# The attention's row sums inverted on ScalarE (exp of minus ln) in place of VectorE's reciprocal

### What is the reference?

```python
def _L0_ffn_ref(x, ...):                       # H = 12 heads of D = 16
    h = _ln(x, ln1_g, ln1_b)
    q, k, v = jnp.split(h @ in_w.T + in_b, 3, axis=-1)
    ...
    scores = jnp.einsum('bqhd,bkhd->bhqk', q, k) / jnp.sqrt(jnp.float32(D))
    attn = jax.nn.softmax(scores, axis=-1)     # the row sums are divided out here
    ctx = jnp.einsum('bhqk,bkhd->bqhd', attn, v).reshape(B, N, E)
    x = x + ctx @ out_w.T + out_b
    x = x + jax.nn.gelu(x @ mlp_w1 + mlp_b1, approximate=False) @ mlp_w2 + mlp_b2
    xm = _ln(x, ln2_g, ln2_b)
    ...                                        # top-2 gates of 4 experts, comb
    for e in range(NEXP):
        he = jax.nn.gelu(xm @ exp_w1[e] + exp_b1[e], approximate=False)
        moe_out = moe_out + comb[..., e:e + 1] * (he @ exp_w2[e] + exp_b2[e])
    return x + moe_out
```

### Which lines change?

Two ScalarE operations, `Ln` from PSUM and `Exp` with a scale of minus one in place, write `inverse`; VectorE waits for them where it waited for TensorE and keeps its two multiplications. ScalarE's list gets four units `sum` (the places are in the diff), and these need the table that holds both exp and ln. All other units keep their order.

```diff
--- before.py
+++ after.py
@@ -166,9 +166,9 @@
         "A.tr A.z*3 B.tr A.xp A.dt*2 A.dtend A.dec*3 B.z*2 B.acc A.dec B.z A.dec*2 B.acc A.dec*4 B.acc B.xp A.dec "
         "B.dt*3 B.dtend A.dec*5 B.dec*5 A.wout*3 A.setup A.scale1 B.dec A.tr B.dec A.gu*2 B.dec A.gu*2 B.dec "
         "A.dn*3 B.dec*3 A.tr B.dec A.qp*3 B.dec*2 A.v*3 A.qk*12 B.dec A.v A.mt*2 A.S2*3 A.w1 A.S2 A.ctx A.S2*4 "
-        "A.ctx B.tr B.gu*4 A.tr A.m1*2 A.w1 A.m1*4 B.tr B.qp*3 B.qk*8 B.v B.qk*4 A.tr B.v*3 A.e1*5 A.gate A.e1*4 "
-        "B.mt A.e1 B.mt A.w1 B.S2*4 B.ctx B.S2*4 A.e1*3 B.ctx A.w1 A.e1*3 B.tr A.e1*2 B.m1*6 A.e1*2 B.w2*2 A.e1*4 "
-        "B.tr B.gate B.e1*9 B.w1 B.e1*3 B.w1 B.e1*6 B.w2 B.e1*3 B.w2 B.e1*3"),
+        "A.sum A.ctx B.tr A.sum B.gu*4 A.tr A.m1*2 A.w1 A.m1*4 B.tr B.qp*3 B.qk*8 B.v B.qk*4 A.tr B.v*3 A.e1*5 "
+        "A.gate A.e1*4 B.mt A.e1 B.mt A.w1 B.S2*4 B.ctx B.S2*4 A.e1*3 B.sum B.ctx A.w1 B.sum A.e1*3 B.tr A.e1*2 "
+        "B.m1*6 A.e1*2 B.w2*2 A.e1*4 B.tr B.gate B.e1*9 B.w1 B.e1*3 B.w1 B.e1*6 B.w2 B.e1*3 B.w2 B.e1*3"),
     DVE_: in_order(
         "A.conv A.norm A.scale B.conv B.norm A.z B.scale A.z*2 A.x1 B.x1 A.dt A.neg A.dt A.dtend A.bx A.rec A.bx "
         "B.z A.rec A.bx A.rec A.bx A.rec A.bx A.rec B.z*2 A.bx A.rec A.bx A.rec A.bx A.rec A.bx A.rec A.bx A.rec "
@@ -188,7 +188,7 @@
 
 TABLES = {"exp_and_others": {"exp", "tanh"}, "natural_log_exp_and_others": {"exp", "ln"}, "silu_and_others": {"silu", "tanh"},
           "gelu_and_others": {"gelu", "tanh"}}
-USES = {"z": {"tanh"}, "dtend": {"exp", "ln"}, "dec": {"exp"}, "gu": {"silu"}, "S2": {"exp"}, "m1": {"gelu"}, "gate": {"exp"},
+USES = {"z": {"tanh"}, "dtend": {"exp", "ln"}, "dec": {"exp"}, "gu": {"silu"}, "S2": {"exp"}, "sum": {"exp", "ln"}, "m1": {"gelu"}, "gate": {"exp"},
         "e1": {"gelu"}}
 
 
@@ -399,6 +399,7 @@
         s_nm, e_nm = signal("max_placed", GB), signal("max_added", GB)
         s_S2, e_S2 = signal("scoresT_done", 4 * GB), signal("exp_done", 4 * GB)
         s_cx, e_cx = signal("ctx_done", GB), signal("ctx_evac", GB)
+        s_inv = signal("row_sums_inverted", GB)
         s_sum, s_ctx = signal("row_sums_spread", GB), signal("ctx_divided", GB)
         s_ow, e_ow, s_x5b = signal("attn_out_done", NT), signal("attn_out_evac", NT), signal("x5_plus_bias", NT)
         s_m1, e_m1 = signal("mlp1_done", MM), signal("mlp1_evac", MM)
@@ -980,6 +981,14 @@
                     if g or k:
                         act.wait_ge(s_ctx.sem, s_ctx.at(g, k))
                     A(cs[:, :, :].rearrange("p a l -> p (a l)"), P[:, bank, 0:MC * L], ACT.Copy).then_inc(e_cx.sem, 1)
+                elif kind == "sum":
+
+                    act.wait_ge(s_sum.sem, s_sum.at(g, k + 1))
+                    if g or k:
+                        act.wait_ge(s_ctx.sem, s_ctx.at(g, k))
+                    v = inverse[:, :, :].rearrange("p a l -> p (a l)")
+                    chain.link(A(v, P[:, bank, 0:MC * L], ACT.Ln))
+                    A(v, v, ACT.Exp, scale=-1.0).then_inc(s_inv.sem, 1)
                 elif kind == "wout":
                     rows = TILES[k][1]
                     act.wait_ge(s_wo.sem, s_wo.at(g, k + 1))
@@ -1300,8 +1309,7 @@
                 elif kind == "sum":
                     if g and k == 0:
                         dve.wait_ge(s_ow.sem, s_ow.at(g - 1))
-                    dve.wait_ge(s_sum.sem, s_sum.at(g, k + 1))
-                    link(T.reciprocal(inverse[:, :, :], P[:, bank, 0:MC * L].rearrange("p (a l) -> p a l", l=L)))
+                    dve.wait_ge(s_inv.sem, s_inv.at(g, k + 1))
                     whole = SPLIT * (NT - 1)
                     halves_of = lambda v: v[:, :, 0:whole].rearrange("p a (c l) -> p a c l", c=NT - 1)
                     v = cxT[:, :, 0:GB * whole].rearrange("p a (c b l) -> p a c b l", c=NT - 1, b=GB)[:, :, :, k, :]
```

### What did one profiled run look like?

The page is one execution under the profiler, slowest core; times in us unless marked ns, Lnnn a source line. Parts: engine busy times, 40 slices in busy tenths (PEclk is TensorE's granted clock), DMA queues, the critical chain, the costliest instruction groups (busy, mean ns, idle before and its releaser), DMA issues.

```text
span 340.5 us, 4897 instructions; the slowest of 8 cores (335.7 to 340.5 us)
## 1 busy us (share of the span) xinstructions
PE 297.8 (87%) x1772; PEld 223.0 (66%) x1772; DVE 221.0 (65%) x394; ACT 175.0 (51%) x356; POOL 85.4 (25%) x71
## 2 busy tenths in 40 slices
PE   2897686745589999899899999999999999999996
PEld 2775432312246756555757787697888788979996
DVE  2527999999897999797556233676448004646851
ACT  1118747954356857603541262858462454567470
POOL 0152256545657456422300210200001002000000
PEclk9979789999997999789858999698999999999999
DMA  7931679852322342400000000002031200023131
GB/s 178 285 107 27 222 211 162 259 102 78 91 68 72 69 127 105 163 0 2 0 2 0 0 3 0 2 0 94 2 102 61 69 3 0 3 92 101 63 97 25
DMA packets 11587, 25.93 MB, mean 76 GB/s; under 512 B 1896, under 2 KB 4116, under 8 KB 11564
## 3 DMA queue, kind: packets, MB, share of 16 engines
q1 hardware_dynamic: 11352, 25.51, 26.6%
q10 hardware_dynamic: 212, 0.12, 0.1%
HBM read 25.12 MB, written 0.51 MB: 75 GB/s over the span
## 4 chain that ended last, share of the span: by engine, by line
PE 68%; DVE 21%; issue 3%; ACT 3%; DMA 2%; POOL 2%; SPq 0%; DVEq 0%; ACTq 0%; POOLq 0%
PE P L572 17%; DVE ring L1241 10%; PE P L647 8%; PE P L580 6%; PE P L581 6%; DVE P L1233 5%; PE P L793 2%; PE P L741 2%; PE P L816 2%; PE P L817 2%; PE P L818 2%; DMA pT<-in_patches 2%; PE P L794 2%; PE P L796 2%; PE P L795 2%
## 5 line engine op out<-in xcount | busy, mean ns | idle before, releaser
L647 PE MATMUL P<-ring,ident 128*128 128x462 f32 (+1 forms) x128 | 56.4, 573 | 18.0 <-POOL ring L1380 17.9
L1241 DVE TENSOR_TENSOR_SCAN ring<-abar,P 128x852 f32<-128x852 f32 x32 | 61.7, 1927 | 2.4 <-PE P L647 1.6
L826 ACT ACTIVATE abar<-dt,negA 128x282 f32<-128x282 f32 x96 | 42.8, 520 | 17.0 <-DVE ring L1241 15.2
L647 PEld LDWEIGHTS P<-ring,ident 128*128 128x128 f32 x128 | 24.0, 201 | 41.9 <-POOL ring L1380 27.5
L1380 POOL TENSOR_TENSOR ring<-ring,bc_early 128x846 f32<-128x846 f32 x16 | 29.2, 1828 | 33.5 <-DVE P L1233 33.5
L826 ACT ACTIVATE ge<-P,vec 128x282 f32<-128x282 f32 x48 | 23.9, 506 | 25.5 <-PE P L797 18.1
L1380 POOL TENSOR_TENSOR ring<-ring,bc 128x846 f32<-128x846 f32 x16 | 29.2, 1828 | 28.1 <-DVE P L1233 27.2
L572 PE MATMUL P<-ew,ge 128*128 128x192 f32 (+1 forms) x144 | 26.7, 340 | 0.0
L572 PEld LDWEIGHTS P<-ew,ge 128*128 128x128 f32 (+1 forms) x144 | 21.6, 170 | 3.1 <-issue 0.3
L1342 DVE SCALAR_TENSOR_TENSOR h0n<-P,comb,h0n 128x192 f32<-128x192 f32 (+1 forms) x24 | 9.7, 409 | 19.3 <-PE P L818 10.3
L1353 POOL TENSOR_TENSOR sm<-sm,half 128x6 f32<-128x6 f32 (+1 forms) x8 | 11.0, 1369 | 38.4 <-DVE sm L1043 22.4
(11 more groups left out here) (202 smaller groups left out, 669.9 us busy)
## 6 DMA issues: line engine op xcount, KB each, us to landing
ew<-in_ew SPq DMA_DIRECT2D x6, 768.0 KB, 5.1
bc_early<-state_rows SPq DMA_DIRECT2D x16, 282.0 KB, 5.3
bc<-state_rows SPq DMA_DIRECT2D x16, 282.0 KB, 5.5
ew<-in_ew SPq DMA_DIRECT2D x6, 576.0 KB, 4.1
w_mw<-in_mw SPq DMA_DIRECT2D x1, 768.0 KB
pT<-in_cw SPq DMA_DIRECT2D x2, 288.0 KB, 4.3
w_mw<-in_mw SPq DMA_DIRECT2D x1, 576.0 KB
w_wgf<-in_wgf SPq DMA_DIRECT2D x1, 512.0 KB, 6.7
```

The lines of the kernel that those rows point to most:

```text
L647: last = mm(P[:, bank + i, 0:MD * GB * (cols.stop - cols.start)], ident[:, :], h[:, :, cols], start=(k == 0), stop=(k == S - 1))
L826: return nc.scalar.activation(out_, in_, func, **kw)
L1241: T.tensor_tensor_scan(ring[:, j % NRING, :], abar[:, j % NABAR, :], bx_in_psum(), 0.0, ALU.mult, ALU.add).then_inc(s_h.sem, 1)
```

### What were the times without the change?

| what | value |
|---|---|
| median of three runs | 342.13 us |
| the profiled execution's own time | 342.28 us |
| its span, slowest core (all cores 335.7 to 340.5) | 340.5 us |
| TensorE busy | 297.8 us (87%) |
| VectorE busy | 221.0 us (65%) |
| ScalarE busy | 175.0 us (51%) |
| table loads of ScalarE | 15, together 19.2 us |
| reciprocals of the row sums on VectorE | 4, together 11.2 us |
| TensorE in the chain that ended last | 68% |

### Did it help?

The edit cost 0.70% of the run time.

The changed kernel takes 344.45 us (median of 14 runs, 343.17 to 345.21) against 342.06 us for the kernel before in the same comparison (14 runs, 341.11 to 343.47): a ratio of 1.0070, 95% interval 1.0056 to 1.0084, so 2.4 us slower. The profiled execution took 343.21 us, its slowest core spans 341.4 us.

A forecast was written before the change was run, and what follows sets the result against it. The prediction took TensorE to bound the kernel from 172 us: group B's 2.6 us loss minus group A's 0.5 us gain is 2.1 us, plus 0.3 us for the clock, giving 344.5 us, range 343.1 to 346.9.

The forecast's parts named there:

- TensorE bounds the kernel from 172 us on: Whole kernel from 172 us: TensorE is busy in nearly every slice, so when the two divisions release it counts, not VectorE's time.
- the way in which the prediction saw itself fail: After B's division: later waits make good the stall, group A keeps all its 0.65 us; end near 341.6 us, no own chance.
- Group B loses 2.6 us: B's first inversion, behind a gelu and a 1.28 us load, starts TensorE's second spread near 257.9, not 255.28: 2.6 us stall.
- The second inversion of group B hides behind expert work: B's second inversion: hidden behind expert work, despite waiting for ScalarE's weight copy and adding a second new load, back to gelu.
- Group A gives 0.5 us: Group A's division: context ready 1.6 us sooner, but TensorE idles only 0.65 us for it, so about 0.5 us returns.
- 0.3 us for the clock after the stall: TensorE after B's stall: 0.3 us added for the chance that the idle time lowers its granted clock.
- The sum, 2.6 less 0.5 plus 0.3 is 2.4 us: Whole kernel: B's 2.6 us loss minus A's 0.5 us gain is 2.1 us, plus 0.3 us for the clock; 344.5 us predicted.

### Why was the prediction right, and where two terms were off?

The main cause: group B's first inversion of the row sums now ends too late for TensorE. It stands in ScalarE's list behind a gelu that TensorE holds back and needs a table load of its own; the copy of the second context waits for the division, and TensorE's second spread of row sums (the product with `pick`) waits for that copy. With that one inversion alone moved to ScalarE, TensorE's second spread of row sums comes 9.08 us after the first in place of 6.38 us and the kernel is 3.05 us slower; with only the second one moved, which brings the same operations and as many table loads, the stretch stays 6.38 us and the ratio is 0.9996 (0.9979 to 1.0014).

*TensorE bounds the kernel from 172 us on.* Right. The changed kernel frees 11.2 us of VectorE and gains nothing by it; a stall of 2.70 us on TensorE is in the measured 2.39 us nearly whole, and group A's small gain makes up most of the difference. From the transposes behind the division to the end the kernel takes 75.08 us where it took 75.00, so nothing was made good later, the way in which the prediction saw itself fail (its 341.6 us for that case should be 341.5, 342.13 less 0.65).

*Group B loses 2.6 us, as the first inversion waits for the gelu and the load and TensorE has nothing to put in.* Right: 2.70 us measured. Laid on the times of before, inversion, division and second spread were forecast for 256.5, 257.3 and 257.9 us; they stand at 256.48 (exp's end), 257.24 and 257.97 us. The causes are two, of like size: with copies in place of ln and exp, so that no table is switched, the stretch from first to second spread falls from 9.08 to 7.66 us. The remaining 1.28 us over 6.38 are put down to the place in ScalarE's list, behind a gelu whose buffer TensorE's expert product must first free; this half is what is left over, not measured alone. VectorE had no such work ahead of it and had the first inversion done at 252.84 us, 2.5 us before ScalarE's ln begins (255.36 on the same times).

The switch cost 1.42 us of path on the medians of 8 cores: 1.28 us for the load, and 0.13 us because the load starts only when the gelu has ended. Without it the next activation starts 0.39 us after the start of the gelu, which lasts 0.50 us; with it the load starts 0.52 us after.

The Trainium skill, in "ScalarE: Activation LUTs", section "What ACT_TABLE_LOAD costs", states a load of about 1283 ns, and the trace agrees (1283 ns, mean of 17). It adds about 1380 ns of drain, about 2.66 us for a switch; here the measurement decides for 1.42 us: the load began 0.02 us after the gelu's end and the ln 0.01 us after the load's end.

*The second inversion of group B hides behind expert work.* Right: moved alone, with two added loads, it left the stretch at 6.38 us and the time at 341.82 us against 341.86.

*Group A gives 0.5 us, most of the 0.65 us for which TensorE idles ahead of the second unit of B's feed-forward part.* Right in direction, mis-sized: 0.25 us on the slowest core. The division did end 1.7 us sooner after A's second context product (7.96 in place of 9.68 us), TensorE's wait went, and the silu table was in place 1.30 us ahead of its first product. The released unit started 0.54 us sooner, but the stage from there to the output projection took 0.29 us longer (5.87 in place of 5.58 us). Two things make up these 0.29 us.

The first is that the 0.65 us is idle time of the weight loads, and these run ahead of the products. In the kernel before, the products on the two sides of that wait are these:

```profile
180.79 0.93 PE L581 MATMUL P<-hT,w_wup 128*128 128x282 f32 x2
181.78 0.74 PE L580 MATMUL P<-hT,w_wgf 128*128 128x282 f32 x2
```

They start 0.99 us apart, where the pairs of products before them start 0.94 us apart. Behind the wait the next weight load follows after 0.34 us, in the flow of the stage after 0.47 us, so 0.13 us of the wait was caught up again. Core 2 of the changed kernel shows this share alone: its clock was back at full level before the released unit, nothing waited, and the stage took 5.71 us, 0.13 us more than 5.58.

The second, the other 0.16 us, is the clock. The windows of the kernel before, on its slowest core, show its return:

```profile
180.00:181.00 1.00, 1.00 (x4) 0.73 (x3) 1.00 (x1) 0.00 (x0) 0.00 (x0) 0.50 0.00 0
181.00:182.00 1.00, 0.94 (x3) 0.35 (x3) 0.69 (x3) 0.16 (x1) 0.00 (x0) 0.81 0.00 0
182.00:184.00 2.00, 2.00 (x9) 1.59 (x9) 0.45 (x1) 0.26 (x2) 0.00 (x0) 1.00 0.00 0
```

And those of the changed kernel, on its slowest core:

```profile
178.70:179.80 1.10, 1.10 (x4) 0.71 (x3) 0.00 (x0) 0.43 (x1) 0.00 (x0) 0.50 0.00 0
179.80:181.80 2.00, 2.00 (x9) 1.63 (x8) 0.45 (x1) 0.41 (x1) 0.00 (x0) 0.94 0.00 0
```

(Columns: length, busy time and instructions of PE, PEld, DVE, ACT and POOL, granted clock, DMA share, GB/s.) A window's 0.81 is a mean: at 0.50 for 0.38 us and at 1.00 for the rest. From this, and by the 0.94 in the same way, the clock came back at 181.4 us in the kernel before, 0.4 us ahead of the released unit (181.78), and in the changed one at 180.0, 0.3 us behind its start (179.76). With group A's inversions alone on ScalarE the kernel took 341.58 us against 341.86, ratio 0.9993 (0.9973 to 1.0013): too little to be shown by the times. Other cores of the changed kernel gained more, 0.9 us on three and 4.2 us on one, but the time is that of the slowest.

*0.3 us for the clock after the stall.* It was meant as a mean, and in the profiled execution the slowest core paid nothing of it. In that execution the clock fell behind the stall on one core of eight, and that core took 11.42 us in place of 9.8 for the next stage; with B's first inversion moved alone it fell on four of eight, the slowest among them. In both it was just the cores that had still had the full clock in group A's second context products; why, no run shows. For the other runs of the changed kernel there is no trace.

The Trainium skill, in "TensorE: Matmul & The Clock Gate", Part 1, says that TensorE drops to half its clock after idling, and that the chip's watch on it is not tied to the kernel's own start, so that the point of change differs from run to run. What the traces show is in line with it, from core to core: the same idle time of 2.4 us cost the clock on some cores and not on others.

*The sum, 2.6 less 0.5 plus 0.3 is 2.4 us, against 2.39 measured.* So near a hit is in part luck: group A's gain was put 0.25 us too high and the clock's 0.3 us was not on the path of the slowest core, and the two misses cancel. On the slowest cores of the two profiles the sum is 2.69 us for the stall, less 0.25 for group A (15.06 for 15.31 us), less 0.06 for the stretch behind the spread (9.82 for 9.88): 2.38 us.

### What carries over to other kernels?

An operation moved to a less busy engine takes a place in that engine's list, and what stands ahead of it there can be held back by the very engine that is to be relieved: read the last wait ahead of the new place, not the share of busy time. Count a change of ScalarE's table as work on the path when the inverted value, not the engine, is what others wait for, and look for a place in the list where the table is right already (not tried here). Of several moved operations the first of a chain may carry all of the cost, and the others none: move them one at a time. And a wait seen at the weight loads is not time lost by the products: compare the starts of the products before counting it as a gain (0.65 us of wait gave 0.25 us here, a part of the rest being the clock).

### What did the runs show of the hardware that was not expected?

Where VectorE takes group A's reciprocals (three profiled kernels, 24 cores), the stretches from A's second context product to the second unit of B's feed-forward part and from there to A's output projection take 9.73 and 5.58 us on every core, whatever its clock in the first: the chain of the two divisions sets that one, and the second ran at full clock. Where ScalarE inverts them (the other three kernels, 24 cores), they take 9.2 and 5.8 to 5.9 us on cores with the clock at 0.50 until the end of the first stretch, 8.7 to 8.8 and 5.7 us on cores where it came back earlier, and 5.54 and 5.58 us on six cores on which it never fell there.

What goes with the fall is TensorE's idle time. At the start of A's second context product the granted clock was still 1.00 on 9 of the 24 cores of the first kind. On all nine TensorE then idled 1.88 us ahead of the second spread, for a context copy that waits for VectorE's division, and the clock fell to 0.50. It was 1.00 on 6 of the 24 cores of the second kind; there the same wait was 0.18 or 0.19 us, and on all six the clock stayed at 1.00. All fifteen cores point to the idle time as the cause, though no run varied it alone; and idle time alone does not decide it, as group B's stall of 2.4 us took the clock on 5 of 16 cores only (the changed kernel and the one with B's first inversion alone moved). Core 3 of the kernel before, then core 3 of the changed kernel, at the second spread:

```profile
175.06 1.75 PE L747 MATMUL P<-gf,pick 128*128 128x423 f32 x2 [1.88 <-ACT gf L826]
```

```profile
172.89 0.95 PE L748 MATMUL P<-gf,pick 128*128 128x423 f32 x2 [0.18 <-ACT gf L827]
```

The windows around that wait on core 3 of the kernel before:

```profile
174.00:175.00 1.00, 0.00 (x0) 0.00 (x0) 0.30 (x2) 0.61 (x2) 0.00 (x0) 0.85 0.00 0
175.00:176.00 1.00, 0.94 (x2) 0.60 (x3) 0.00 (x0) 0.67 (x2) 0.00 (x0) 0.50 0.00 0
```

Such a core takes 11.12 us for the two stretches in place of 15.31, 4.2 us less. It shows nothing in the time, as in each of those three kernels another, slower core had lost its clock before the division began: on the slowest core of the changed kernel it is at 0.50 from 170.0 us, and ln begins at 170.68. There the fall comes ahead of the first inversion, and what decides which cores fall so early is open.
